# One layer on eight cores: several DRAM round trips and a vector mask done by TensorE, another order of attention units, and first loads issued one stage earlier

**Trace summary.** The page is one execution under the profiler, slowest core; times in us unless marked ns, Lnnn a source line. Parts: engine busy times, 40 slices in busy tenths (PEclk is TensorE's granted clock), DMA queues, the critical chain, the costliest instruction groups (busy, mean ns, idle before and its releaser), DMA issues.

```text
span 4318.1 us, 52566 instructions; the slowest of 8 cores (4121.4 to 4318.1 us)
## 1 busy us (share of the span) xinstructions
PE 3673.6 (85%) x17674; PEld 1788.9 (41%) x17674; DVE 2228.0 (52%) x3468; ACT 1890.7 (44%) x2100; POOL 323.2 (7%) x164
## 2 busy tenths in 40 slices
PE   3799897988968888877888859987999999578998
PEld 1344343433434445544454424433444444233443
DVE  5201142333047676655676643126888888575333
ACT  2433322333446666545565431016777777341000
POOL 2300132333100000000000000000000000000000
PEclk9899998999989999989999879998999999799999
DMA  7866698888754664563445165425666666397444
GB/s 220 224 212 195 197 221 182 232 219 220 245 141 74 89 113 81 100 103 71 65 82 90 18 201 81 68 49 200 218 221 212 222 214 221 124 330 243 162 150 145
DMA packets 226212, 697.00 MB, mean 161 GB/s; under 512 B 75424, under 2 KB 124704, under 8 KB 159904
## 3 DMA queue, kind: packets, MB, share of 16 engines
q1 hardware_dynamic: 216736, 626.53, 51.2%
q10 hardware_dynamic: 9216, 67.11, 8.5%
HBM read 609.58 MB, written 83.99 MB: 161 GB/s over the span
## 4 chain that ended last, share of the span: by engine, by line
PE 54%; DMA 24%; DVE 9%; issue 5%; ACT 4%; POOL 2%; SPq 1%; another core or an unknown queue 1%; DVEq 0%; ACTq 0%; POOLq 0%
PE gyz L1219 10%; PE gxw L1219 8%; PE dps L1403 5%; DMA abw<-wd 5%; DMA st<-stat 4%; PE t_ps L662 3%; PE pj L527 3%; PE pj L528 3%; PE pj L529 3%; DMA out<-xd 2%; DMA hraw<-h_sp 2%; PE oj L980 2%; PE oj L981 2%; PE oj L982 2%; DMA raw<-x_rows 2%
## 5 line engine op out<-in xcount | busy, mean ns | idle before, releaser
L1403 PE MATMUL dps<-dq,hq 128*128 128x512 f16 x2048 | 467.8, 391 | 100.2 <-DVE dq L1366 73.2
L774 ACT CAST ptb<-t_ps 128x512 bf16<-128x512 f32 (+1 forms) x576 | 306.9, 550 | 474.1 <-PE t_ps L662 392.0
L721 DVE TENSOR_TENSOR ptb<-t_ps,ptb 128x512 bf16<-128x512 f32 (+1 forms) x576 | 360.5, 643 | 258.2 <-ACT ptb L774 251.8
L662 PE MATMUL t_ps<-id_s,sring 128*128 128x128 f32 x2304 | 365.4, 284 | 25.1 <-ACT sring L785 25.1
L662 PEld LDWEIGHTS t_ps<-id_s,sring 128*128 128x128 f32 x2304 | 303.1, 148 | 145.6 <-issue 46.5
L714 DVE TENSOR_SCALAR_CACHE_REDUCE sring<-s_ps 128x512 f32<-128x512 f32 x448 | 292.4, 688 | 125.7 <-PE s_ps L652 96.8
L1403 PEld LDWEIGHTS dps<-dq,hq 128*128 128x128 f16 x2048 | 203.2, 100 | 364.7 <-issue 141.2
L680 PE MATMUL o_ps<-ptb,vt 128*128 128x512 bf16 (+1 forms) x576 | 217.5, 378 | 152.0 <-DVE ptb L721 147.1
L480 ACT ACTIVATE raw<-raw 128x2048 f32<-128x2048 f32 x128 | 244.1, 1907 | 178.9 <-DMA raw<-wu 129.5
L785 ACT ACTIVATE sring<-sring,nbias 128x2048 f32<-128x2048 f32 (+3 forms) x192 | 302.6, 1576 | 6.8 <-DVE nbias L711 6.7
L650 PE MATMUL s_ps<-kt,qt 128*128 128x512 bf16 x576 | 224.0, 389 | 69.0 <-DVE sring L714 39.3
(11 more groups left out here) (140 smaller groups left out, 6256.8 us busy)
## 6 DMA issues: line engine op xcount, KB each, us to landing
raw<-wg SPq DMA_DIRECT2D x64, 1024.0 KB, 11.4
raw<-wu SPq DMA_DIRECT2D x64, 1024.0 KB, 12.1
abw<-wd ACTq DMA_DIRECT2D x64, 1024.0 KB, 12.2
fraw<-wg SPq DMA_DIRECT2D x64, 1024.0 KB, 4.9
fraw<-wu SPq DMA_DIRECT2D x64, 1024.0 KB, 8.6
draw<-wd SPq DMA_DIRECT2D x64, 1024.0 KB, 7.0
raw<-x_rows SPq DMA_DIRECT2D x32, 1024.0 KB, 12.1
raw<-x_cols SPq DMA_DIRECT2D x32, 1024.0 KB, 14.9
```

Of the source, the lines that this page charges most:

```text
L662: last = TE.transpose(t_ps[m % 3][:, h * 128:(h + 1) * 128], src, id32[:, :])
L721: VE.tensor_tensor(ptb[:, pc + 512:pc + 1024].rearrange("p (h q) -> p h q", h=4)[:, :, r:], t_ps[m % 3][:, :].rearrange("p (h q) -> p h q" ...
L774: SE.copy(ptb[:, pc:pc + 512].rearrange("p (h q) -> p h q", h=4)[:, :, r:], t_ps[m % 3][:, :].rearrange("p (h q) -> p h q", h=4)[:, :, r:] ...
L1403: last = TE.matmul(dps[i][:, :], hq[:, f * NTOK + i * 128:f * NTOK + (i + 1) * 128], dq[:, (n % 3) * 2048 + b * 512:(n % 3) * 2048 + (b + ...
```

**Old kernel.**

| what | value |
|---|---|
| time, median of 3 runs (lowest to highest) | 4306.14 us (4291.39 to 4333.83) |
| profiled execution, its time | 4319.98 us |
| its span on the slowest core, core 3 | 4318.1 us |
| spans of the eight cores | 4121.4, 4187.5, 4308.1, 4318.1, 4317.3, 4316.5, 4293.4, 4301.8 us |
| busy on core 3: PE, DVE, ACT, POOL | 85%, 52%, 44%, 7% of the span |
| mean granted TensorE clock of core 3 | 0.941 |
| DMA over the span of core 3 | 697.00 MB, 161 GB/s |

**Computes.**

```python
x = x + attn(layernorm(x))          # B=2, T=4096, DM=2048; 16 heads, 4 kv heads, HD=128
x = x + ffn(layernorm(x))           # I=8192
# attn: q, k, v = x@wq, x@wk, x@wv; causal softmax(q k^T / sqrt(128)) v; then @ wo
# layernorm: (x - mean) / sqrt(var + eps), no weights
# ffn, every matrix product of it:
#   ws = mean(|w|) + eps;  wq = clip(round(w / ws), -1, 1)
#   xs = max(|x|, rows) / 127 + eps;  xq = clip(round(x / xs), -128, 127)
#   y  = (xq @ wq.T) * xs * ws
# ffn = down(silu(gate(x)) * up(x))
```

**Patch.**

- **Means.** The mean of the first 512 tokens is made by 16 fp32 matmuls with a matrix of ones instead of by a write to DRAM and a read; the first x and k weights are loaded first, the weights into the still unused q weight buffers. The later loads and evictions are put in another order.
- **Mask.** A fourth bf16 matmul, of the identity and the mask, adds the mask in PSUM; the add on VectorE goes.
- **Denominators.** VectorE puts their reciprocals on four diagonals, one fp32 matmul with ones spreads them, and VectorE copies the result; the write to DRAM and the read go.
- **Row scales** ahead of down are spread by two fp32 matmuls in the same way.
- **Units.** Each group of 8 takes 1, 3, 5, 7, 8, 6, 4, 2 blocks instead of 8, 1, 7, 2, 6, 3, 5, 4 and its reverse. The score ring has 60 places instead of 40; k and v of a group are kept in 10 places of a block each instead of 16, and loaded in two parts.
- **Sums of down's weights** in attention: the load of the next tile but one is issued after each sum, instead of the next.
- **First loads.** 7 of the 16 blocks of wo and the first attention rows are loaded inside attention, gate's first three tiles inside the output projection, and down's first four weight tiles and four h rows inside gate. Two barriers and the stage for the weight scales go; their instructions stand in the output projection.
- **Residual slots.** The residual and output tiles of down get 8 slots instead of 4, and stores no longer alternate with loads.

The core of the diff:

```diff
     w = [[("W", i, q) for q in range(4)] for i in range(6)]
-    out = [rows[0] + w[0] + xs[0] + [("T", 0)] + w[1]]
...
-            it = w[2] + sums(3)
-        elif j in (2, 3, 4, 6, 8):
+            it = rows[1] + w[2] + xs[1] + [("T", 1)]
+        elif j in (1, 2, 3, 4, 6, 8, 10):
             it = sums(8)
         elif j in (5, 7):
-            it = w[2 + (j - 3) // 2] + sums(4)
+            it = w[3 + (j - 5) // 2] + sums(4)
         elif j == 9:
-            it = w[5] + sums(4)
-        elif j == 10:
-            it = rows[2] + sums(4)
+            it = w[5] + rows[2]
         elif j == 11:
-            it = sums(1) + xs[2] + rows[3]
+            it = xs[2] + rows[3]
         elif j >= 21:
             it = [("T", 7)] * (j == 21) + sums(8)
         elif j % 2 == 0:
...
-SIZES = (8, 1, 7, 2, 6, 3, 5, 4)
-SIZES_B = (5, 4, 6, 3, 7, 2, 8, 1)
-UNITS = [(g, nb - 1) for g in range(4) for nb in (SIZES if g % 2 == 0 else SIZES_B)]
+
+UNITS = [(g, nb - 1) for g in range(4) for nb in (1, 3, 5, 7, 8, 6, 4, 2)]
 NU = len(UNITS)
-RING = 40
-S_END = [sum(4 * (i + 1) for _, i in UNITS[:n + 1]) for n in range(NU)]
+RING = 60
+F_END = [sum(4 * (i + 1) for _, i in UNITS[:n + 1]) for n in range(NU)]
 LEAD = 6
-
...
 def attention_order():
 
+
     flat = [(n, h, b) for n, (g, i) in enumerate(UNITS) for h in range(4) for b in range(i + 1)]
+    f = 0
     s = 0
     m = 0
     for n, (g, i) in enumerate(UNITS):
         total = 4 * (i + 1)
-        first = min(S_END[n] + LEAD, S_END[min(n + 1, NU - 1)])
-        last = S_END[min(n + 1, NU - 1)]
+        last = F_END[min(n + 1, NU - 1)]
+        first = min(F_END[n] + LEAD, last)
         for p in range(total):
             want = first + min(last - first, -(-(last - first) * (p * 5) // (total * 4)))
-            while s < want:
-                yield ("S", s) + flat[s]
+            while f < want:
+                yield ("S", s) + flat[f]
+                f += 1
+                s += 1
+            if p == total - 1:
+                yield ("D", s, n)
                 s += 1
             yield ("T", m, n, p // 4, p % 4)
             m += 1
 
 
 ORDER = list(attention_order())
-N_STEP = 4 * sum(i + 1 for _, i in UNITS)
+S_END = [1 + max(st[1] for st in ORDER if st[0] == "S" and st[2] == n) for n in range(NU)]
+D_AT = [st[1] for st in ORDER if st[0] == "D"]
 LAG = 2
...
                 yield it
-                if it[0] != "T":
+                if it in ring_no:
                     ring_done[0] += 1
                 if it[0] == "R" and it[2] == 3:
                     late.append((ring_done[0] + 4, ("S", it[1])))
-                    late.append((ring_done[0] + 6, ("M", it[1])))
+                    if it[1]:
+                        late.append((ring_done[0] + 6, ("M", it[1])))
             for due in [d for d in late if d[0] <= ring_done[0]]:
...
                 continue
+            if it[:2] == ("W", 0):
+                SY.dma_start(out=rslot(it), in_=d_wk[it[2] * 128:(it[2] + 1) * 128, :]).then_inc(w0_in[it[2]], 16)
+                continue
...
                 VE.wait_ge(raw_in[ring_no[it] % 4], raw_count(it))
-                VE.wait_ge(mean_in, 16 * (t + 1))
+                if t:
+                    VE.wait_ge(mean_in, 16 * t)
+                elif q == 0:
+                    VE.wait_ge(mean_mm, 1)
+                    VE.tensor_scalar(mbc[:, :], pj[7][:, :], float(1.0 / DM), None, op0=OP.mult)
+                    VE.drain()
                 sl = rslot(it).rearrange("p (a b) -> p a b", a=4)
...
     def p_pe():
+        TE.wait_ge(eps_set, 2)
+        for q in range(4):
+            it = ("X", 0, q)
+            TE.wait_ge(raw_in[ring_no[it] % 4], raw_count(it))
+            for a in range(4):
+                last = TE.matmul(pj[7][:, :], ones[:, :], rslot(it)[:, a * 512:(a + 1) * 512],
+                                 start=(q == 0 and a == 0), stop=(q == 3 and a == 3))
+        last.then_inc(mean_mm, 1)
         for j, job in enumerate(JOBS):
...
-        kv_load(1)
-        for n in range(NU):
-            g = UNITS[n][0]
-            SY.wait_ge(a_den, n + 1)
-            SY.dma_start(out=d_rd[n, :].rearrange("(h p) -> p h", p=128),
-                         in_=rden[:, (n % 2) * 8 + 4:(n % 2) * 8 + 8],
-                         allow_slow_non_contiguous=True).then_inc(den_out, 16)
-            SY.wait_ge(den_out, 16 * (n + 1))
-            if n >= 2:
-                SY.wait_ge(o_f, n - 1)
-            SY.dma_start(out=dbc[:, (n % 2) * 512:(n % 2 + 1) * 512],
-                         in_=d_rd[n, :].partition_broadcast(128)).then_inc(den_in[n % 2], 16)
-            if n >= 1:
-                o_store(n - 1)
-            if n + 3 < NU and n >= 1:
+        k_load(0, 0, 2)
+        SY.dma_start(out=of[:, :], in_=d_mask).then_inc(cst_in, 16)
+        q_load(1)
+        k_load(0, 2, 8)
+        v_load(0, 0, 2)
+        q_load(2)
+        q_load(3)
+        v_load(0, 2, 8)
+        k_load(1, 0, 2)
+        v_load(1, 0, 2)
+        for n in range(1, NU + 1):
+            g = n // 8
+            if n + 3 < NU:
                 q_load(n + 3)
...
+
+    def wo_place(k):
+
+        if 2 <= k < 7:
+            return slice((4 + k) * 2048, (5 + k) * 2048)
+        return slice((k + 2) % 4 * 2048, ((k + 2) % 4 + 1) * 2048)
+
+    def early_loads():
+        SY.wait_ge(a_t, t_end(NU - 3))
+        for k in range(7):
+            SY.dma_start(out=sring[:, wo_place(k)], in_=d_wo[k * 128:(k + 1) * 128, :]).then_inc(wo_early[k], 16)
+        SY.wait_ge(a_s, S_END[NU - 1])
+        SY.wait_ge(o_st[0], 16 * 13)
+        SY.dma_start(out=qt[:, :], in_=d_o[0:128, :]).then_inc(ot_in[0], 16)
 
...
+            kh = kt[:, 0:5120].rearrange("p (c j w) -> p j c w", c=4, w=32)[:, j0:j0 + 4]
+            kl = kt[:, 5120:10240].rearrange("p (c j w) -> p j c w", c=4, w=32)[:, j0:j0 + 4]
             out = bank[:, :].rearrange("p (j c w) -> p j c w", j=4, c=4)
             TE.matmul(out, qh, kh, start=True, stop=False)
             TE.matmul(out, qh, kl, start=False, stop=False)
-            TE.matmul(out, ql, kh, start=False, stop=True).then_inc(a_s, 1)
+            if b < i:
+                TE.matmul(out, ql, kh, start=False, stop=True).then_inc(a_s, 1)
+            else:
+                TE.matmul(out, ql, kh, start=False, stop=False)
+                TE.matmul(bank[:, :], idb[:, :], mask[:, :], start=False, stop=True).then_inc(a_s, 1)
+
+        def denominators(s, n):
+            TE.wait_ge(a_den, n + 1)
+            TE.wait_ge(a_ev, s - 2)
+            TE.matmul(s_ps[s % 3][:, :], ones[:, :], diag[:, :], start=True, stop=True).then_inc(a_s, 1)
 
         def turn(m, n, b, c):
...
             mc = (n % 2) * 32 + h * (i + 1) + b
+            VE.tensor_scalar(dst, s_ps[s % 3][:, :], 1.0, NEG, op0=OP.mult, op1=OP.max,
+                             accum_out=cmx[:, mc:mc + 1]).then_inc(a_ev, 1)
             if b == i:
-                VE.tensor_tensor(dst, s_ps[s % 3][:, :], mask[:, :], op=OP.add).then_inc(a_ev, 1)
-                VE.wait_ge(a_ev, s + 1)
-                VE.tensor_scalar(dst, dst, 1.0, NEG, op0=OP.mult, op1=OP.max, accum_out=cmx[:, mc:mc + 1])
                 VE.drain()
                 m0 = mc - i
                 VE.tensor_reduce(nbias[:, (n % 2) * 4 + h:(n % 2) * 4 + h + 1], cmx[:, m0:m0 + i + 1], axis=AX,
                                  op=OP.max, negate=True).then_inc(a_bias, 1)
-            else:
-                VE.tensor_scalar(dst, s_ps[s % 3][:, :], 1.0, NEG, op0=OP.mult, op1=OP.max,
-                                 accum_out=cmx[:, mc:mc + 1]).then_inc(a_ev, 1)
+
+        def spread(s, n):
+            VE.wait_ge(a_s, s + 1)
+            VE.tensor_copy(dbc[:, :], s_ps[s % 3][:, :]).then_inc(a_ev, 1)
 
...
                 VE.drain()
-                VE.reciprocal(rden[:, c + 4:c + 8], rden[:, c:c + 4]).then_inc(a_den, 1)
+                VE.reciprocal(rden[:, c + 4:c + 8], rden[:, c:c + 4])
             else:
-                VE.reciprocal(rden[:, c + 4:c + 8], den[:, c:c + 4]).then_inc(a_den, 1)
+                VE.reciprocal(rden[:, c + 4:c + 8], den[:, c:c + 4])
+            VE.drain()
+            for h in range(4):
+                last = VE.tensor_scalar(diag[:, h * 128:(h + 1) * 128], id32[:, :], rden[:, c + 4 + h:c + 5 + h], None,
+                                        op0=OP.mult)
+            last.then_inc(a_den, 1)
 
         def out_scale(n):
             VE.wait_ge(a_pv, t_end(n))
-            VE.wait_ge(den_in[n % 2], 16 * (n // 2 + 1))
-            if n >= 2:
-                VE.wait_ge(o_lo, n - 1)
-            VE.tensor_tensor(of[:, (n % 2) * 512:(n % 2 + 1) * 512], o_ps[n % 2][:, :],
-                             dbc[:, (n % 2) * 512:(n % 2 + 1) * 512], op=OP.mult).then_inc(o_f, 1)
-
+            VE.wait_ge(a_ev, D_AT[n] + 1)
+            if n >= 1:
+                VE.wait_ge(o_lo, n)
+            else:
+                VE.wait_ge(mask_set, 2)
+            VE.tensor_tensor(of[:, :], o_ps[n % 2][:, :], dbc[:, :], op=OP.mult).then_inc(o_f, 1)
+
```

(173 more changed lines are left out.)

243 lines of the change are left out of this document (103 added, 140 removed).

**Predicted.** Most stages were taken as bound by TensorE, with the change acting mainly on gaps between and inside them. Savings of 25 + 15 + 10 + 45 + 30 + 25 + 18 + 25 + 12 = 205 us gave 4100 us, range 4000 to 4185 us.

**Outcome.** The edit saved 6.8% of the run time.

The changed kernel took 4010.03 us (median of 4 runs, 4004.61 to 4070.52). On the same occasion the kernel before took 4319.99 us (median of 4, 4291.39 to 4428.23). The ratio is 0.9324, with a 95% interval of 0.9281 to 0.9367, or 310 us less. For the changed kernel the time in this sense is 4008.04 us.

The account below looks back on a forecast made before the run.

Parts of the forecast that it names:

- Attention, 49 us of added matmuls against 60 us back: In attention, 128 mask matmuls add 29 us and 32 denominator matmuls 20 us; 60 us come back, 10 net.
- VectorE loses 128 adds: In attention, VectorE's 128 fewer adds help cut TensorE's 222 idle us; part of 60 us back, no size of its own.
- Units of neighbouring size: In attention, they spread scores evenly over turns; part of the 60 us back, with no size of its own.
- ScalarE waits less for tiles of down's weights: In attention, shorter ScalarE waits for these tiles; part of the 60 us back, with no size of its own.
- Projections, 25 + 15 us: Before attention: mean without round trip and x, weights loaded first give 25 us; the projections' new load order 15 us.
- Into the output projection and into gate, 45 + 30 us: Loads under the stage ahead save 45 of TensorE's 50 idle us before output projection, 30 of 45 before gate.
- Down, 25 + 18 + 25 + 12 us: Down: write and first read ahead 25 us, early 6 MB 18, serial stores in later passes 25, last stores 12.
- The way to the other side: Attention longer by 130 us from added matmuls, narrower k/v storage; most other gaps stay: 4360 us, chance of slower 0.02.

**Why the prediction was right on the time and wrong on where it comes from.**

The prediction said 4100 us with a range of 4000 to 4185 us, from a sum of 205 us. The time is 4010 us, inside the range near its lower end, and 310 us below the kernel before. The main cause of the outcome is that attention runs with few stalls, 165 us of 295 on core 7, and of its parts the largest is that the denominators no longer go through DRAM: put back alone, the trips cost 220 us (4228 against 4008 us), the mask on VectorE 75 us, and long units beside short ones 60 us. These are prices in the changed kernel and overlap, as their sum of 355 us is more than the whole gain of 310 us. The 220 us are no share of the 165 either: on the slowest cores 144 of them lie in attention and 41 behind it, and VectorE's waits for the read are 134.0 us there, where they were 17.9 us on core 3 of the kernel before. What their removal took out of the kernel before is, by the traces, above all their harm to other transfers: 1 MB tiles of down's weights landed in 11.7 us there and in 4.9 us after, and the small writes alone, with no engine waiting for a read behind them, bring the landing back to 12.6 us and cost 53 us. How the 165 us divide over the three parts stays open, and the larger score ring and the loading of k and v in two parts were not tried by themselves. The prediction gave attention 10 us.

- **Attention, 49 us of added matmuls against 60 us back.** This is the step that failed. The added work was sized well, 56 us. What came back was mis-sized: 211 idle us of TensorE went to 58, not to 151, and its own busy time fell for the old work by 68 us, because the granted clock rose from 0.93 to 1.00. The sum had no term for the clock, and none for the end of the denominators' trips, which it counted only as 20 us of added matmuls (0.87 us each was measured, 0.63 us forecast). The windows of before had attention at 0.94 with DMA engines busy for 0.48 of the time at 84 GB/s, while down's first pass moved 330 GB/s at 0.99. By an estimate from these two rows, 84 GB/s should have kept them busy for 0.25. That surplus was the sign of costly small packets.
- **VectorE loses 128 adds.** It was named, but not priced. With the mask alone given back to VectorE the kernel took 4083 us, 75 us more, although TensorE then had 128 matmuls fewer. A score tile's mask, maximum and reduction stand ahead of the low parts that TensorE waits for.
- **Units of neighbouring size.** It was named, and is worth 60 us: with long units beside short ones, and nothing else changed, the kernel took 4069 us. With denominators through DRAM the same order was the faster one (4161 against 4211 us in kernels that differ only in it). The rising and falling order pays because the trips are gone, so its price depends on them.
- **ScalarE waits less for tiles of down's weights.** The waits went, but the issue two tiles ahead isn't what removed them. With one tile ahead again the kernel took 4009 us, no change, because tiles now land in 4.9 us, where they took 11.7 us on core 3 before. With the denominators in DRAM as well it took 59 us more than with them alone.
- **Projections, 25 + 15 us.** Missed: attention starts 8.6 us later. The first product does start earlier, at 49.7 instead of 64.5 us. But its eviction needs the row scales, which still go through DRAM (a write of 18.10 us from 71.42 us), and the mean of the second block of rows too, which is there at 143.9 us. Between 100 and 200 us TensorE is busy for 56.5 instead of 75.3 us, at a granted clock of 0.76 instead of 0.85, and the lead is gone. A round trip that was hidden behind the first came to the front. The load of the mask, which TensorE now needs before its first score, adds a few us more: it waits for VectorE's copy of it for 29.9 us, where it waited for k for 25.4 us on the same core.
- **Into the output projection and into gate, 45 + 30 us.** Nearly right: 60 us. Of the 120 us behind attention TensorE idles for 10 us (core 7) instead of 50 (core 3). Ahead of gate 30 of 65 us stay idle, instead of 45, as the write of the row scales (16.63 us) and a load of up's weights (6.70 us) are still in the chain.
- **Down, 25 + 18 + 25 + 12 us.** Right: 80 us were forecast and 85 measured. Its first pass is as bound by DMA as before (0.97 of the engines, 327 GB/s), only shorter, and the later passes have lost their gaps. None of the parts outside attention was put back by itself, so these stages are read from the two traces alone.
- **The way to the other side**, attention longer by 130 us through added matmuls and narrower k and v storage, did not come: TensorE waited for k for 1.0 us in all in attention of core 7.

The errors had opposite signs, 155 us too little in attention against 49 us too much in the projections and 15 us too much ahead of gate, so the total looks better than its terms.

**What to carry to other kernels.**

A tiny write to DRAM with 4-byte packets is not only a latency. Look at what it does to the large transfers in flight: compare bytes per second with the DMA busy share of a stage, and look for 1 MB loads whose landing time differs between stages. If a matmul with ones can put row values along the free axis, its 0.87 us is cheap even on a busy TensorE.

An engine that is idle for 17% in many short waits can be worth more than its idle time: here 68 us of granted clock came back with 153 us of idle time. And when two parts of a change share a stage, price them together: an order of units that hides a round trip is a bad order once the trip is gone, and the other way round.

**What the runs showed that was not expected.**

- Thirty writes of 2 KB each, in packets of 4 bytes, raised the median landing of 1 MB loads on another queue from 4.9 to 12.6 us and cost the kernel 53 us, with no engine waiting for a read behind them.
- TensorE, VectorE and ScalarE stall together for up to 11 us while such writes are about, which the trace puts down to something remote. In the kernel before, ScalarE had 70.3 us of them in attention on core 3 and none on cores 0 and 1, which finished 130 to 200 us earlier; in the changed kernel ScalarE has none on any core looked at. With the writes alone put back they return. The writes are not enough by themselves, though: with the trips put back, core 3 had none of these stalls and spans 4083.9 us, where core 5 had them and spans 4207.9 us. What the engines wait for in them stays open. The Trainium skill, page "Runtime: NRT & Kernel Launch", section "Instruction fetch mechanics", says that each sequencer fetches its instructions through a DMA queue of its own and that this is mostly hidden. Late instructions would fit the stalls, but the record speaks against them. Of 20 such stalls of over 1 us on ScalarE and VectorE of core 3 before, 18 have no recorded packet of an instruction queue in flight. As only two such queues are recorded, this does not exclude it.
- The granted clock of attention went from 0.93 to 1.00 with more matmuls in less time, once waits like the one of 7.24 us were gone; in the kernels with the trips put back it was 0.92 to 0.95 again. That the gaps lower it is read from these rows together, and was not tried by itself.
